# Group 2's context by keys among the last scores, and the front half's norm ahead of the back's

**Profiler page.** One profiled execution on the slowest core, in us unless ns is written; L12 is line 12 of the kernel. 1 busy time (PEld: TensorE's weight loads), 2 busy tenths in 40 slices (PEclk: granted clock), 3 DMA queues, 4 the chain that ended last, 5 costly groups with the idle time before them and its releaser, 6 DMA issues.

```text
span 142.6 us, 3220 instructions; the slowest of 8 cores (141.1 to 142.6 us)
## 1 busy us (share of the span) xinstructions
PE 130.1 (91%) x920; PEld 97.5 (68%) x920; DVE 82.2 (58%) x211; ACT 89.0 (62%) x199; POOL 35.8 (25%) x64
## 2 busy tenths in 40 slices
PE   4999799999889999999999999697799979999992
PEld 1358499999744765676475564544599758999991
DVE  1629886564489899899659910025475767453011
ACT  4027898752468899687658487772452168996420
POOL 6326650000448330024113133312200134200000
PEclk9999999999999999999999999999999999999999
DMA  3977004631100000000000000000000000000002
GB/s 107 186 265 253 2 5 94 152 87 12 66 0 2 0 7 0 0 0 0 7 0 0 0 5 0 0 5 0 2 0 0 5 0 7 0 5 5 5 0 74
DMA packets 2612, 4.84 MB, mean 34 GB/s; under 512 B 672, under 2 KB 1056, under 8 KB 2592
## 3 DMA queue, kind: packets, MB, share of 16 engines
q1 hardware_dynamic: 2448, 4.56, 11.6%
q10 hardware_dynamic: 144, 0.01, 0.1%
HBM read 4.30 MB, written 0.26 MB: 32 GB/s over the span
## 4 chain that ended last, share of the span: by engine, by line
PE 82%; issue 5%; DVE 5%; ACT 3%; POOL 1%; DVEq 0%; ACTq 0%; POOLq 0%
PE psum L413 22%; PE psum L932 9%; PE psum L892 8%; PE psum L447 8%; PE psum L966 7%; PE psum L728 6%; PE psum L301 4%; PE psum L310 4%; PE psum L894 3%; PE psum L855 3%; PE psum L250 1%; PE psum L326 1%; PE psum L995 1%; ACT place L334 1%; PE psum L1044 1%
## 5 line engine op out<-in xcount | busy, mean ns | idle before, releaser
L413 PE MATMUL psum<-wide,h 128*128 128x256 f32 x256 | 32.0, 285 | 1.4 <-DVE place L357 1.3
L413 PEld LDWEIGHTS psum<-wide,h 128*128 128x128 f32 x256 | 31.0, 192 | 2.3 <-issue 2.2
L943 ACT ACTIVATE place<-psum 128x512 f32<-128x512 f32 x40 | 22.3, 618 | 9.3 <-PE psum L932 9.1
L901 DVE TENSOR_REDUCE neg_max<-psum 128x1 f32<-128x384 f32 (+3 forms) x44 | 25.7, 637 | 3.7 <-PE psum L894 3.2
L892 PE MATMUL psum<-wide,qT 128*128 128x512 f32 (+1 forms) x44 | 18.4, 427 | 0.4
L932 PE MATMUL psum<-qT,wide 128*128 128x384 f32 (+2 forms) x64 | 17.9, 356 | 0.5 <-ACT place L943 0.2
L954 POOL TENSOR_SCALAR_AFFINE_SELECT place<-place 128x512 f32<-128x512 f32 x16 | 10.0, 635 | 32.2 <-ACT place L943 32.2
L728 PE MATMUL psum<-zero 128*128 128x512 bf16 x44 | 14.0, 452 | 2.0 <-DVE ones L1198 2.0
L183 POOL TENSOR_TENSOR ln_factor<-ln_base,exponent 128x2 f32<-128x2 f32 x8 | 5.6, 694 | 32.1 <-DVE ln_base L163 31.8
L437 ACT ACTIVATE hy<-psum,scales 128x256 f32<-128x256 f32 x16 | 7.6, 477 | 9.1 <-PE psum L413 8.9
L932 PEld LDWEIGHTS psum<-qT,wide 128*128 128x128 f32 x64 | 10.3, 192 | 3.4 <-issue 3.1
(11 more groups left out here) (126 smaller groups left out, 219.6 us busy)
## 6 DMA issues: line engine op xcount, KB each, us to landing
raw_h<-in_ffn_h SPq DMA_DIRECT2D x4, 512.0 KB, 4.7
raw_w<-in_ffn_w SPq DMA_DIRECT2D x2, 256.0 KB, 4.1
place<-in_attn_w SPq DMA_DIRECT2D x2, 256.0 KB, 3.9
x<-in_x SPq DMA_DIRECT2D x1, 256.0 KB, 2.9
w<-in_ffn_w SPq DMA_DIRECT2D x1, 256.0 KB, 2.7
wa<-in_attn_qkvo SPq DMA_DIRECT2D x1, 256.0 KB, 5.1
iw<-in_attn_w SPq DMA_DIRECT2D x1, 256.0 KB, 2.7
out_x<-x SPq DMA_DIRECT2D x2, 128.0 KB, 1.9
```

Source lines behind the costliest of these rows:

```text
L413: last = pe.matmul(bank, w[:, k, cols], self.b.H[:, j, src, k, dp], start=(k == 0 and dp == HI), stop=(k == KC - 1 and dp == LO))
L901: v.tensor_reduce(neg_max[:, c % 2, i, r0:r0 + n], seen, AX_X, ALU.max, negate=True).then_inc(X.read["dve"], 1)
L943: act.activation(PT[:, c % 2, u], psum[:, score_bank(n), :], ACT.Exp, scale=SCALE).then_inc(exps, 1)
```

**Timings so far.**

| | us |
|---|---|
| median of 3 runs (144.15 to 144.52) | 144.48 |
| the profiled execution's own time | 144.43 |
| its span (slowest of 8 cores, 141.1 to 142.6) | 142.6 |
| TensorE busy | 130.1 (91%) |
| ScalarE busy | 89.0 (62%) |
| VectorE busy | 82.2 (58%) |
| GpSimd busy | 35.8 (25%) |

**Task.**

```python
x = x + 0.5 * ffn(layernorm(x))
h = rms_norm(layernorm(x), norm1_w)
q, k, v = h @ wq.T, h @ wk.T, h @ wv.T           # 16 heads of 8, rope on q and k
scores = jnp.where(causal, q @ k.T / sqrt(8), -jnp.inf)
ctx = softmax(scores) @ v
y = layernorm(x) + ctx @ wo.T
h2 = rms_norm(y, norm2_w)
x = x + y + (silu(h2 @ w1.T) * (h2 @ w3.T)) @ w2.T
x = x + 0.5 * ffn(layernorm(x))
```

**Change tried.** At the top, the number of clock-keeping products behind the back's output projection goes from three to one. In group 3's scores, group 2's context is issued in three pieces (key 0 after unit 3, key 1 after unit 6, keys 3 and 2 after the last unit) instead of whole after unit 5. The last group's front context goes to bank 4 and the back one to bank 7, the other way round than before. The copy of group 2's context and the copy of the last transposed maxima move from ScalarE to VectorE. Behind that, the order of the calls on TensorE, ScalarE and VectorE changes: cT and wo of the front ahead of the back's context transposes, the front's second norm and the xT of the front ahead of the back's squares and addition.

```diff
--- before.py
+++ after.py
@@ -525,13 +525,14 @@
 NU = len(UNITS)
 
 KEEP_CLOCK = {"start": 16, "xT f": 2, "hT 0": 2, "hT 1": 2, "qkv 3": 5, "columns 2": 3,
-              "cT 0": 1, "wo 0": 2, "wo": 3, "xT ia": 4, "xT a": 4}
+              "cT 0": 1, "wo 0": 2, "wo": 1, "xT ia": 4, "xT a": 4}
 XT_AFTER = 1
 Y_AFTER = 2
 IY_AFTER = 2
 
 MT_BEFORE, CONTEXT_AT, CONTEXT_READ_AT = 8, 5, 7
 KEY_ORDER = [0, 1, 3, 2]
+LAST_CONTEXT_AT = {3: KEY_ORDER[0:1], 6: KEY_ORDER[1:2], NU - 1: KEY_ORDER[2:]}
 
 
 def misc_uses():
@@ -542,11 +543,11 @@
     uses += [(("kT", 1), "act", 1), (("qT", 1), "act", 0)]
     uses += [(("kT", 2), "act", 5), (("qT", 2), "act", 6), (("kT", 3), "act_k3", 1)]
     uses += [(("mT", 0), "act", 0), (("qT", 3), "act", 0), (("mT", 1), "act", 0)]
-    uses += [(("mT", 2), "act", 0), (("ctxT", 0), "dve", 1), (("mT", 3), "act", 0), (("ctxT", 1), "dve", 1)]
+    uses += [(("mT", 2), "act", 0), (("ctxT", 0), "dve", 1), (("mT", 3), "dve", 0), (("ctxT", 1), "dve", 1)]
     uses += [(("ctxT", 2), "dve", 1)]
 
-    uses += [(("last ctxT", 0), "dve", 0), (("cT", 0), "act", 2), (("last ctxT", 1), "dve", 1)]
-    return uses + [(("wo", 0), "dve", 3), (("cT", 1), "dve", 5), (("wo", 1), "dve", 6)]
+    uses += [(("last ctxT", 0), "dve", 0), (("cT", 0), "act", 2), (("wo", 0), "dve", 3)]
+    return uses + [(("last ctxT", 1), "dve", 1), (("cT", 1), "dve", 5), (("wo", 1), "dve", 6)]
 
 
 def build(nc, x_in, ffn_w12, ffn_h, ffn_w3, ffn_scales, ffn_s3, attn_qkvo, attn_w13, attn_w2, attn_norms,
@@ -624,7 +625,7 @@
         C = Ring(sem, psum, "last", last_uses(), (M, X))
         CTX_BANK, SCORE_BANKS = 7, [5, 6]
         LAST_SCORE_BANKS = [5, 6, 2, 3]
-        LAST_CTX_BANK = [CTX_BANK, 4]
+        LAST_CTX_BANK = [4, CTX_BANK]
 
         f1 = Ffn(nc, fb, sem, "f1", A, ["a"], dve_chunks=(3,))
         f2 = Ffn(nc, fb, sem, "f2", C, ["ia", "a"], dve_chunks=(2, 3))
@@ -661,7 +662,7 @@
         qk_hi, qk_lo, last_qk_lo = sem("qk_hi"), sem("qk_lo"), sem("last_qk_lo")
         max_hi, max_ready = sem("max_hi"), sem("max_ready")
         scores, exps, masks = sem("scores"), sem("exps"), sem("masks")
-        ctx_done, ctx_read = sem("ctx_done"), sem("ctx_read")
+        ctx_done, ctx_read, last_ctx_read = sem("ctx_done"), sem("ctx_read"), sem("last_ctx_read")
         recips, cT_hi = sem("recips"), sem("cT_hi")
         x_done = sem("x_done")
         stored = sem("stored")
@@ -968,13 +969,14 @@
                                  stop=(j == (KEY_ORDER[-1] if past == S else NTH - 1)))
             return last
 
-        def pe_group_context(pe, c):
-
-            if c > 0:
+        def pe_group_context(pe, c, keys=KEY_ORDER):
+
+            if c > 0 and keys[0] == KEY_ORDER[0]:
                 pe.wait_ge(ctx_read, c)
-            for key in KEY_ORDER:
+            for key in keys:
                 last = pe_context(pe, c, key)
-            last.then_inc(ctx_done, 1)
+            if keys[-1] == KEY_ORDER[-1]:
+                last.then_inc(ctx_done, 1)
 
         def act_context(act, c):
             if c >= 2:
@@ -986,7 +988,16 @@
             c, cols = NG - 1, slice(j * SH, (j + 1) * SH)
             M.wait_filled(act, ("ctxT", c - 2))
             act.wait_ge(ctx_done, c + 1 + j)
-            act.activation(ctxs[:, c % 2, cols], psum[:, LAST_CTX_BANK[j], cols], ACT.Copy).then_inc(ctx_read, 1)
+            act.activation(ctxs[:, c % 2, cols], psum[:, LAST_CTX_BANK[j], cols], ACT.Copy).then_inc(last_ctx_read, 1)
+
+        def dve_context(dve, c):
+            M.wait_filled(dve, ("ctxT", c - 2))
+            dve.wait_ge(ctx_done, c + 1)
+            v.tensor_copy(ctxs[:, c % 2], psum[:, CTX_BANK, :]).then_inc(ctx_read, 1)
+
+        def dve_q(dve, name, c):
+            M.wait_filled(dve, (name, c))
+            v.tensor_copy(qT[:, c], M.bank((name, c))).then_inc(M.read["dve"], 1)
 
         def pe_ctxT(pe, c):
             bank = M.pe_take(pe, ("ctxT", c))
@@ -997,7 +1008,7 @@
 
         def pe_last_ctxT(pe, j):
             bank = M.pe_take(pe, ("last ctxT", j), SH)
-            pe.wait_ge(ctx_read, NG + j)
+            pe.wait_ge(last_ctx_read, j + 1)
             for i in range(NTH):
                 at = j * SH + i * P
                 last = pe.transpose(bank[:, i * P:(i + 1) * P], ctxs[:, (NG - 1) % 2, at:at + P], ident[:, :])
@@ -1160,21 +1171,22 @@
                 act_k(act, 3, [HG - 1])
                 for c in range(NG):
                     for u in range(NU):
-                        if u == MT_BEFORE and c + 1 < NG:
+                        if u == MT_BEFORE and c + 1 < NG - 1:
                             act_q(act, "mT", c + 1)
                         act_exp(act, c, u)
                         if c == 0 and u == 3:
                             act_q(act, "qT", 3)
-                        if c > 0 and u == CONTEXT_READ_AT:
+                        if 0 < c < NG - 1 and u == CONTEXT_READ_AT:
                             act_context(act, c - 1)
                 act_last_context(act, 0)
                 act_table(act, ACT.Silu)
+                act_cT(act, 0)
                 act_last_context(act, 1)
-                act_cT(act, 0)
-                for j in range(HALVES):
-                    M.wait_read(act, ("wo", j))
-                    ln[2].act_squares(act, j, y2h[j], fb.t[:, j])
+                M.wait_read(act, ("wo", 0))
+                ln[2].act_squares(act, 0, y2h[0], fb.t[:, 0])
                 f2.act_xT(act, "ia", 0, norms[:, 1:2])
+                M.wait_read(act, ("wo", 1))
+                ln[2].act_squares(act, 1, y2h[1], fb.t[:, 1])
                 for j in range(HALVES):
                     for c in range(KC):
                         f2.act_inner(act, j, c)
@@ -1258,18 +1270,20 @@
                         if c == NG - 1 and unit == max_units(c)[3]:
                             dve_group_ctxT(dve, 0)
                     dve_max_parts(dve, c)
+                dve_q(dve, "mT", NG - 1)
                 X.wait_read(dve, (NG - 1, max_units(NG - 1)[-1]))
-                v.memset(psum[:, LAST_CTX_BANK[1], :], 0.0).then_inc(v_zeroed, 1)
+                v.memset(psum[:, LAST_CTX_BANK[0], :], 0.0).then_inc(v_zeroed, 1)
                 for j in range(HALVES):
                     dve_layernorm(dve, j)
-                for c in range(1, NG - 1):
-                    dve_group_ctxT(dve, c)
+                dve_group_ctxT(dve, 1)
+                dve_context(dve, NG - 2)
+                dve_group_ctxT(dve, NG - 2)
                 dve_last_ctxT(dve, 0)
+                dve_attn(dve, 0)
                 dve_last_ctxT(dve, 1)
-                dve_attn(dve, 0)
                 dve_cT(dve, 1)
+                ln[2].dve_normalise(dve, 0, fb.xn[:, 0], y2h[0], False).then_inc(f2.xn_ready.sem, 1)
                 dve_attn(dve, 1)
-                ln[2].dve_normalise(dve, 0, fb.xn[:, 0], y2h[0], False).then_inc(f2.xn_ready.sem, 1)
                 f2.dve_xT(dve, "ia", 0, norms[:, 1:2])
                 dve_residual(dve, 0)
                 ln[2].dve_normalise(dve, 1, fb.xn[:, 1], y2h[1], False).then_inc(f2.xn_ready.sem, 1)
@@ -1385,28 +1399,30 @@
                         pe_scores(pe, c, u)
                         if c == 0 and u == 1:
                             pe_columns(pe, [("qT", 3)])
-                        if c > 0 and u == CONTEXT_AT:
+                        if 0 < c < NG - 1 and u == CONTEXT_AT:
                             pe_group_context(pe, c - 1)
+                        if c == NG - 1 and u in LAST_CONTEXT_AT:
+                            pe_group_context(pe, c - 1, LAST_CONTEXT_AT[u])
                         if 0 < c < NG - 1 and u == CONTEXT_READ_AT + 2:
                             pe_ctxT(pe, c - 1)
                         next_max(2 if u == NU - 1 else 1)
                 c = NG - 1
-                pe.wait_ge(ctx_read, c)
+                pe.wait_ge(v_zeroed, 1)
                 for key in range(NTH):
                     last = pe_context(pe, c, key, LAST_CTX_BANK[0], 0, SH)
                 last.then_inc(ctx_done, 1)
                 pe_ctxT(pe, c - 1)
-                pe.wait_ge(v_zeroed, 1)
+                pe_last_ctxT(pe, 0)
                 for key in KEY_ORDER[:2]:
                     pe_context(pe, c, key, LAST_CTX_BANK[1], SH)
-                pe_last_ctxT(pe, 0)
+                pe.wait_ge(exps, NU * NG)
+                pe_cT(pe, 0)
                 for key in KEY_ORDER[2:]:
                     last = pe_context(pe, c, key, LAST_CTX_BANK[1], SH)
                 last.then_inc(ctx_done, 1)
-                pe_cT(pe, 0)
+                pe_wo(pe, 0)
+                pe_keep_clock(pe, "cT 0", LAST_CTX_BANK[0])
                 pe_last_ctxT(pe, 1)
-                pe_keep_clock(pe, "cT 0")
-                pe_wo(pe, 0)
                 pe_keep_clock(pe, "wo 0")
                 pe_cT(pe, 1)
                 pe_wo(pe, 1)
```

**After the run.** The kernel now needs 1.4% less time.

The changed kernel took 142.30 us (median of 4 runs, 141.87 to 142.71) against 144.39 us for the kernel before (median of 4, 144.15 to 144.52): a ratio of 0.9857, 95% interval 0.9830 to 0.9884, about 2.1 us less. Its profiled execution spans 140.9 us on the slowest core (139.5 to 140.9), against 142.6 us. The granted TensorE clock stayed at 1.00 around the change.

What follows compares the result with a forecast made beforehand. TensorE was taken to set the pace, with holes left by other engines. Terms: 1.6 + 0.5 less up to 0.3, about 2.0 us, so 144.48 to 142.5 us, range 141.9 to 143.4.

Steps and rivals of the forecast that it cites:

- The last front context starts about 1.6 us earlier: Last scores: with group 2's context split and copies on VectorE, the last front context starts near 90.0, some 1.6 us earlier.
- near 90.1: Last scores on ScalarE: ten exponentials at 0.51 us each from about 84.9 end near 90.1 instead of 92.4.
- GpSimd's masks: Start of the last front context: bound now by GpSimd's masks, no longer by the copy, so near 90.0.
- The norm of the front ahead of the back's addition, a further 0.5 us: Behind the last front context: front norm before the back's addition, front projection before the back's transposes, gain 0.5 us or so.
- The back's norm gives up to 0.3 us back: At the gated products: the back's norm, later relative to the front's, costs 0 to 0.3 us of the gain.
- The shift lasts to the end: From the gated products on: TensorE is nearly full to the end, so the gain of about 2.0 us should last.
- The way to the other side, a falling clock: Around the norms: TensorE's clock falls for some four microseconds, giving 2 us or more back, 145.0 us; chance of slower 0.05.

**Why the prediction was right, and where its steps were off.**

Forecast were 142.5 us, within 141.9 to 143.4; measured 142.3 us. The main cause of the gain is that group 2's context no longer stands as one block of 2.35 us among the last scores, in front of the exponentials, and that its copy no longer stands on ScalarE: with this part alone, and the old order behind it, the kernel took 142.97 us against 144.41, and the first inner output product came 1.34 us earlier, of 1.79 us with the whole change (counted from the start of group 1's context on the same core). The new order behind it (with one clock-keeping product, a product of zeros that only keeps TensorE busy, instead of three), alone on the kernel before, took 143.89 us and gave 0.46 us. Undone one after another, the split by keys is worth 0.81 us (the changed kernel with the context whole: 143.25 us), the two copies on VectorE with the front context's own bank 0.52 us, the order behind 0.46 us; together 1.79. Another sequence could share them out otherwise.

So the direction, the time and most of the steps were right. Two terms of the sum, 1.6 us for the start of the last front context and 0.5 us for the order behind it, were off in opposite ways: 1.33 and 0.68 us arrived at the gated products. That their sum came out at 2.01 us, where 2.1 were forecast, is in part luck. Below, times under 30 us count from the start of group 1's context, all others from the start of the span.

- **The last front context starts about 1.6 us earlier.** Right for the front context itself: its copy came 1.63 us earlier. The forecast for the last exponential was too early: "near 90.1", measured 90.76, or 90.5 less the later start of this core. ScalarE still waited 0.20 us once for a score, and nine exponentials in a row took 4.92 us where 0.51 us each gives 4.6. Splitting the context doesn't remove its TensorE time, it only puts it where the four PSUM banks that take the scores cover most of it.
- **What sets the start of the front context, and what lies behind it.** The forecast named GpSimd's masks. For the front context that fits: its second key was loaded at 90.67, 0.11 us behind its mask. But the chain of waits of the changed kernel goes another way, through group 2's context (each line: start us, us, what):

```profile
89.63 0.82 PE psum L967 x16
90.45 0.03 issue
90.47 0.02 DVEq L995
90.50 0.04 issue
90.54 0.70 DVE ctxs L996
91.24 0.14 issue
91.38 0.64 PE psum L1006 x4
...
92.11 0.27 DVE recip L1023
```

Its last keys, VectorE's copy (0.70), the transposes (0.64) and VectorE's divisions come one after the other, and TensorE waited 0.26 us for that copy. The front context runs in the shadow of it. This chain, which the forecast left out, sets what comes through: the transposes of group 2's context start 1.30 us earlier than before (11.62 for 12.92), and with the old order behind, the gated products came 1.33 us earlier, not 1.63. With the context whole, these transposes start at 12.40: 0.52 us before the kernel before and 0.78 us behind the changed one, as the inner output does (0.52 and 0.81). There TensorE waits 0.73 us for the masks.
- **The norm of the front ahead of the back's addition, a further 0.5 us.** It was 0.68 us at the gated products and 0.45 us net at the inner output, and its explanation was incomplete. The forecast gave all of it to the norm's place and the projection's, and read the norm of the kernel before as waiting for the back's addition. It waited as long for its own factor, which GpSimd finished at 99.56, 0.03 us ahead of the addition's end:

```profile
98.87 0.69 POOL L183 TENSOR_TENSOR ln_factor<-ln_base,exponent 128x2 f32<-128x2 f32 x1
```

So by these rows the norm's place had next to nothing to win without an earlier projection of the front. Taken apart, from the kernel with the old order behind (inner output at 26.07): the front's cT and projection ahead of the back's transposes, with the old norm order and three clock-keeping products, made it 0.25 us worse (26.32; 143.22 us), because the back's projection came at 17.95 instead of 17.55 and the front's norm still stood behind its addition. The norm ahead of that addition then gave 0.38 us (25.94; 142.92 us), and one clock-keeping product instead of three 0.32 us (25.62; 142.30 us). In the kernel before, the third such product ended at 99.72 and the xT began at 100.30, so it cost nothing; in the new order the rows are ready sooner, and it stood in the way. The forecast counted these products only as a risk, never as time, and here they are most of what the order behind gave.
- **The back's norm gives up to 0.3 us back.** Right: 2.01 us were gained at the gated products, 1.79 us at the inner output, 0.22 us less. VectorE waited 1.00 us for the back's factor, and TensorE began the back's xT 0.04 us after its twelve products, 1.71 us behind the first of them, where it was 1.51 us in the kernel before.
- **The shift lasts to the end.** Right: 1.82 us at the last feed-forward's first gated products, on the profiled cores.
- **The way to the other side, a falling clock.** It did not happen in the changed kernel: TensorE was busy for 0.86 of the 2 us from 96 us, and for 1.80 of the next 2, and the clock stayed at 1.00. A small change of the order brought it on. With the norm order alone put back, TensorE was idle 0.85 us ahead of the xT and busy for only 1.15 of those next 2 us; the clock fell to 0.50 on half of the cores, which came 0.68 to 0.95 us later to the inner output (the forecast put 2 us or more on it), and the kernel took 143.94 us. With two more clock-keeping products it took 143.22 us, at 1.00 on all cores, though on another chip. So the new norm order pays twice: 0.70 us on cores with a full clock, and a hole short enough that one clock-keeping product sufficed in all runs of the changed kernel. The Trainium skill ("TensorE: Matmul & The Clock Gate", section "What's actually happening") says that the gate sets the array's clock by how busy the array has been recently. The three runs agree with that in so far as only the least busy of them lost its clock; why half of its cores kept theirs they don't show.

**What to carry to other kernels.**

A block of work whose result is needed late, but which stands in an in-order queue ahead of what another engine is waiting for, can be cut into pieces and put where the buffers between the two engines cover them; then ask which chain the freed time lands on (here group 2's copy, transposes and divisions on VectorE). Clock-keeping products belong to an order of work, not to a kernel: whenever a wait near them gets shorter or longer, count them anew, since here two of them cost 0.32 us in one order, and in the other the kernel with two more was 0.7 us faster. With cores that start a stage up to 1.4 us apart, differences of 0.3 us are read from start times counted from an event ahead of the change, and not from whole spans.

**What the runs showed of the hardware.**

- The same program with the same hole in TensorE's work (0.85 us, behind a stretch with 0.88 of 2 us busy) lost its clock on three to five of eight cores, and on different ones from execution to execution; the others kept 1.00. What tells them apart was not tested, nor whether another chip does the same.
- ScalarE's change of table between the last exponentials and the second norm, in the changed kernel:

```profile
91.63 1.28 ACT L723 ACT_TABLE_LOAD   x1
...
92.93 0.20 ACT L723 ACTIVATE warm<-ones 128x1 f32<-128x1 f32 x1
```

The load begins 0.02 us behind the copy that ended at 91.61, takes 1.28 us, and the next activation starts 0.02 us after it. The Trainium skill ("ScalarE: Activation LUTs", section "What ACT_TABLE_LOAD costs") gives about 1283 ns for the load, with which the trace agrees, and about 1380 ns of drain on top for each change; this trace shows no such time, and the measurement decides. It matters, since cT's copy stood at 93.97 on the same engine, and with 1.38 us more behind the 93.13 at which the activation ended it could start at 94.51 at the earliest (an estimate from the page's figure).
